# Products left in PSUM, and the router's transposes at other places in TensorE's order

**Trace summary.** How to read it: one execution, slowest core, us unless ns; L and a number is a source line. 1 busy time by engine, 2 the same in 40 slices (tenths; PEclk the granted TensorE clock), 3 DMA queues, 4 the chain that set the end, 5 groups by cost and what they waited for, 6 DMA issues and landing times.

```text
span 162.2 us, 2463 instructions
## 1 busy us (share of the span) xinstructions
PE 154.5 (95%) x904; PEld 131.0 (81%) x904; DVE 111.7 (69%) x224; ACT 67.8 (42%) x121; POOL 57.2 (35%) x50
## 2 busy tenths in 40 slices
PE   7999899899999999999999799999999999999991
PEld 2477698789897788888889488888888888888890
DVE  0878999785986756799999947917444744444453
ACT  3385775754618622474335812324222222222210
POOL 0679956469767480555467310000000000000000
PEclk9999999999999999999999999999999999999999
DMA  3976353032030003033000000000000300000003
GB/s 107 349 246 191 82 203 107 0 97 76 29 97 0 2 0 101 0 97 97 0 4 0 0 0 2 4 0 0 0 0 4 129 0 0 0 2 4 0 0 129
DMA packets 4620, 8.76 MB, mean 54 GB/s; under 512 B 768, under 2 KB 1408, under 8 KB 4608
## 3 DMA queue, kind: packets, MB, share of 16 engines
q1 hardware_dynamic: 4176, 8.34, 16.3%
q10 hardware_dynamic: 432, 0.27, 0.5%
HBM read 7.55 MB, written 1.05 MB: 53 GB/s over the span
## 4 chain that ended last, share of the span: by engine, by line
PE 65%; DVE 21%; issue 4%; ACT 4%; POOL 3%; DVEq 0%; ACTq 0%; POOLq 0%
PE z L685 36%; PE y L710 22%; DVE act L587 5%; PE z L720 4%; DVE act_lo L552 4%; DVE norm L485 2%; DVE w_lo L558 2%; POOL gated L337 2%; DVE stats L468 2%; DVE hT_lo L492 1%; ACT act_hi L388 1%; ACT silu L416 1%; POOL rstd L299 1%; PE y L627 1%; DVE x_sb L498 1%
## 5 line engine op out<-in xcount | busy, mean ns | idle before, releaser
L685 PE MATMUL z<-hT_hi,w_hi 128*128 128x512 f32 x120 | 47.4, 395 | 1.1 <-ACT hT_hi L362 0.9
L685 PE MATMUL z<-hT_hi,w_lo 128*128 128x512 f32 x120 | 47.1, 393 | 0.0
L710 PE MATMUL y<-w_hi,act_lo 128*128 128x256 f32 x152 | 43.5, 286 | 1.0 <-DVE act_lo L552 0.9
L552 DVE TENSOR_TENSOR act_lo<-act,act_hi 128x512 fp32r<-128x512 f32 x38 | 33.6, 884 | 14.8 <-ACT act_hi L388 14.5
L710 PE MATMUL y<-w_hi,act_hi 128*128 128x256 f32 x152 | 43.0, 283 | 0.0
L710 PE MATMUL y<-w_lo,act_hi 128*128 128x256 f32 x152 | 42.9, 283 | 0.0
L416 ACT ACTIVATE silu<-z 128x512 f32<-128x512 f32 x38 | 22.6, 595 | 41.1 <-PE z L685 41.1
L685 PE MATMUL z<-hT_lo,w_hi 128*128 128x512 f32 x120 | 37.3, 392 | 0.0
L289 POOL TENSOR_TENSOR w_lo<-raw,w_hi 128x768 fp32r<-128x768 f32 (+1 forms) x15 | 27.5, 1845 | 20.3 <-ACT w_hi L353 18.9
L388 ACT CAST act_hi<-act 128x512 fp32r<-128x512 f32 x38 | 23.4, 617 | 19.7 <-DVE act L587 19.4
L710 PEld LDWEIGHTS y<-w_hi,act_lo 128*128 128x128 f32 x152 | 29.0, 191 | 3.2 <-DVE act_lo L552 1.5
(11 more groups left out here) (52 smaller groups left out, 80.8 us busy)
## 6 DMA issues: line engine op xcount, KB each, us to landing
raw<-weights_dram SPq DMA_DIRECT2D x11, 384.0 KB, 3.1
raw<-weights_dram SPq DMA_DIRECT2D x8, 256.0 KB, 4.5
x_sb<-x_dram SPq DMA_DIRECT2D x4, 256.0 KB, 4.4
out_dram<-x_sb SPq DMA_DIRECT2D x2, 256.0 KB, 2.5
out_dram<-x_sb SPq DMA_DIRECT2D x2, 128.0 KB, 2.0
out_dram<-x_sb ACTq DMA_DIRECT2D x2, 128.0 KB, 2.1
consts_sb<-consts_dram SPq DMA_DIRECT2D x1, 68.0 KB, 3.7
ids_sb<-token_ids_dram ACTq DMA_DIRECT2D x1, 4.0 KB, 3.9
```

The source lines that it names most:

```text
L552: nc.vector.tensor_tensor(act_lo[:, i, :], act[:, i, :], act_hi[:, i, :].bitcast(F32), ALU.subtract)\
L685: return nc.tensor.matmul(bank[:], w[b][:, c, cols], tokens[:, h, k, :], **flags)
L710: last = nc.tensor.matmul(o, a[:, q % BUFFERS, rows], w[b][:, c, wd], start=(first and j == 0), stop=(c == CHUNKS[b] - 1 and j == 2), skip ...
```

**Old kernel.**

- median of 3 runs: 164.85 us (164.64 to 165.0)
- profiled execution: 164.04 us, span 162.2 us
- TensorE matmul busy: 154.5 us (95%), granted clock 0.999
- VectorE, ScalarE, GpSimd busy: 111.7, 67.8, 57.2 us
- chain that ended last: PE 65%, DVE 21%, issue 4%, ACT 4%, POOL 3%

**Computes.**

```python
def block0(h, token_ids, W):                    # 4 experts of 256, chosen by the token's id
    for e in range(4):
        y = (silu(h @ W[e].T) * (h @ W[e].T)) @ W[e]        # gate, up and down share W
        out = where(expert(token_ids) == e, y, out)
def block1(h, Wg, W1, W2, W3):                  # 8 experts of 176, best two by router score
    top_s, top_i = top_k(h @ Wg.T, 2); w = onehot-weighted softmax(top_s)
    for e in range(8):
        y += w[..., e] * ((silu(h @ W1[e].T) * (h @ W2[e].T)) @ W3[e].T)
x = x + block0(layernorm(x), ids, ctx)
x = x + block1(layernorm(x), Wg, W1, W2, W3)
```

**Change tried.** In block 0 `act` is written over the step's z bank in PSUM instead of an SBUF buffer, so the bank comes free with `act_lo` instead of `act`. In block 1 the gated product is written over the second z bank, `act` reads it there and stays in SBUF, and the two banks come free with `act`. At the first step of block 1, VectorE makes the last step's `act_lo` before the gated product. In the table, half 0's score transposes go from step 16's slot 0 to step 15's slot 1, its gate transposes from step 17's slot 0 to step 16's slot 1, half 1's score matmuls from step 23's slot 0 to its slot 1, and the inverse deviation of block 0's half 1 one step later.

```diff
@@ -77,18 +77,18 @@
 STAGES = {
     "sum": (None, 1, 2),
     "statistics": (None, 2, 3),
-    "inverse_deviation": (1, 3, 4),
+    "inverse_deviation": (2, 3, 4),
     "normalise": (4, 3, 4),
     "transpose_tokens": ((7, 0), (6, 0), (6, 1)),
     "tokens_hi": (7, 5, 6),
     "tokens_lo": (6, 4, 6),
-    "scores": (None, (7, 0), (7, 0)),
+    "scores": (None, (7, 0), (7, 1)),
     "score_rows": (None, 7, 7),
-    "transpose_scores": (None, (8, 0), (8, 0)),
+    "transpose_scores": (None, (7, 1), (8, 0)),
     "best_two": (None, 7, 8),
     "tanh": (None, 7, 8),
     "softmax": (None, 7, 8),
-    "transpose_gates": ((3, 0), (9, 0), (10, 1)),
+    "transpose_gates": ((3, 0), (8, 1), (10, 1)),
     "gates_out": (2, 8, 9),
 }
 
@@ -241,6 +241,10 @@
 
             return [z[q % 4]] if STEPS[q][0] == 0 else z[2 * (q % 2):2 * (q % 2) + 2]
 
+        def act_place(q):
+
+            return z_banks(q)[0][:] if STEPS[q][0] == 0 else act[:, q % BUFFERS, :]
+
         def tiles_of(h):
             return range(h * HALF_TILES, (h + 1) * HALF_TILES)
 
@@ -385,7 +389,7 @@
                 if q >= BUFFERS:
 
                     act_e.wait_ge(down_done, q - BUFFERS + 1)
-                nc.scalar.copy(act_hi[:, q % BUFFERS, :], act[:, q % BUFFERS, :]).then_inc(act_hi_done, 1)
+                nc.scalar.copy(act_hi[:, q % BUFFERS, :], act_place(q)).then_inc(act_hi_done, 1)
 
             def spread_gates(h):
 
@@ -549,7 +553,7 @@
 
                     dve.wait_ge(down_done, q - BUFFERS + 1)
                 i = q % BUFFERS
-                nc.vector.tensor_tensor(act_lo[:, i, :], act[:, i, :], act_hi[:, i, :].bitcast(F32), ALU.subtract)\
+                nc.vector.tensor_tensor(act_lo[:, i, :], act_place(q), act_hi[:, i, :].bitcast(F32), ALU.subtract)\
                     .then_inc(act_lo_done, 1)
 
             def weight_lo(b, c):
@@ -568,23 +572,26 @@
             statistics(0, 1, x_sb)
             for q, (b, h, c) in enumerate(STEPS):
                 i = q % BUFFERS
+                if q == FIRST[1, 0]:
+
+                    act_low(q - 1)
                 if b == 1:
 
                     dve.wait_ge(up_done, q + 1)
                     if c == 0:
 
                         dve.wait_ge(gate_done, ln_no(b, h) + 1)
-                    nc.vector.tensor_tensor(gated[:, i, :], gate[:, h, :], z_banks(q)[1][:], ALU.mult)\
+                    nc.vector.tensor_tensor(z_banks(q)[1][:], gate[:, h, :], z_banks(q)[1][:], ALU.mult)\
                         .then_inc(gated_done, 1)
-                if q >= 1:
+                if q >= 1 and q != FIRST[1, 0]:
                     act_low(q - 1)
 
                 dve.wait_ge(gated_done, q + 1)
                 if b == 1:
 
                     dve.wait_ge(silu_done, q + 1)
-                factor = z_banks(q)[0][:] if b == 0 else silu[:, i, :]
-                nc.vector.tensor_tensor(act[:, i, :], gated[:, i, :], factor, ALU.mult).then_inc(act_done, 1)
+                factors = (gated[:, i, :], z_banks(q)[0][:]) if b == 0 else (z_banks(q)[1][:], silu[:, i, :])
+                nc.vector.tensor_tensor(act_place(q), *factors, ALU.mult).then_inc(act_done, 1)
                 for piece in SPLIT_AT.get(q, ()):
                     if piece in VECTOR_LO:
                         weight_lo(*piece)
@@ -671,14 +678,14 @@
                 wait_lo(pe, b, c)
 
                 if q >= len(z) and b == 0:
-                    pe.wait_ge(act_done, q - len(z) + 1)
+                    pe.wait_ge(act_lo_done, q - len(z) + 1)
                 elif b == 1 and q < FIRST[1, 0] + 2:
 
-                    pe.wait_ge(act_done, 2 * q - FIRST[1, 0] - 2)
+                    pe.wait_ge(act_lo_done, 2 * q - FIRST[1, 0] - 2)
                 elif b == 1:
 
-                    pe.wait_ge(silu_done, q - 1)
-                    pe.wait_ge(gated_done, q - 1)
+
+                    pe.wait_ge(act_done, q - 1)
                 for m, bank in enumerate(z_banks(q)):
                     def product(w, tokens, k, **flags):
                         cols = slice((m * KD + k) * P, (m * KD + k + 1) * P)
```

**Estimate beforehand.** TensorE was taken to bound the kernel, busy 154.5 of 162.2 us. Minus 1.0, 0.3 and 0.4, plus 0.8 and 0.4, gave about minus 0.5 us: 164.3 us, range 163.0 to 165.4.

**After the run.** Run time went down by 1.2%.

The changed kernel took 162.38 us (median; 162.35 to 163.43), the kernel before on the same chip 164.75 us: a ratio of the means of 0.9877, 95% interval 0.9829 to 0.9926. On a second chip the pair was 162.23 against 164.19 us, again 0.9877 (0.9858 to 0.9897). So the change makes the kernel about 2.0 us faster. The profiled executions are 162.40 us (span 160.6) against 164.04 us (span 162.2).

The account below looks back on a forecast made before the run.

Parts of the forecast that it names:

- The mechanism: VectorE's products of two SBUF operands stretch while GpSimd works (act 2.32 us); with one operand in PSUM they stay near 0.68.
- the scores' wait for hT_lo: Half 1's score matmuls waited 1.03 us for VectorE; placed behind a down product they should not wait: minus 1.0 us.
- the wait near 51 us: TensorE's wait for act_lo near 51 us, claimed to go entirely: minus 0.3 us.
- the wait near 20 us: TensorE's wait for act_lo near 20 us, claimed to give perhaps 0.4 of its 0.6 us.
- the wait of the score transposes: At the change of blocks, half 0's score transposes wait for their rows from ScalarE: plus about 0.8 us.
- step 17's wait for step 15's act_lo: At the change of blocks, up of step 17 waits for act_lo until about 63.0, TensorE ready at 62.6: plus 0.4 us.
- the diff reaches little else: Beyond TensorE's idle 0.71 us (16 to 24), 0.27 (48 to 56) and 1.03 (88 to 96), little can move.
- The strongest case for slower: Routing delays step 15's act_lo 1.5 us more, relief near 20 us misses TensorE: about 166.2 us; chance of slower 0.2.

**Why the prediction was wrong.**

The forecast was 0.5 us faster; measured were 2.0 us. The main cause of the measured gain is that TensorE lost four stretches of waiting, worth 3.13 us by the starts of its instructions, while the change cost 1.14 us at the change of blocks and 0.26 us at 31 us. Two of the four, 1.47 us, were waits for block 0's act_lo, near 20 and 51 us, which went with block 0's act in PSUM (the new table alone took some 0.45 us off the first). Two, 1.66 us, stood in block 1, and half 0's earlier router ended them. Neither half of the change suffices. On one chip the placement in PSUM with the old table took 165.39 us, the new table with all products in SBUF 163.63 us, both together 162.23 us, and the kernel before 164.19 us. Of the placement, block 0's counts: without it the kernel took 163.6 us, without block 1's 162.45 us. (hT_hi and hT_lo are the rounded part and the rest of a half's transposed tokens; "up" and "down" of a step are its two matrix products.)

- **The mechanism was right.** The forecast said that VectorE's operations with two SBUF operands stretch while GpSimd works and stop doing so with one operand in PSUM. Near 20 us act_lo went from 1.78 to 0.68 us under the same overlap with GpSimd.
- **The step that failed: the price of a removed wait.** The forecast took waits at the idle time that the profile shows, 1.0 us for the scores' wait for hT_lo and 0.3 us for the wait near 51 us, and the wait near 20 us at only 0.4 of its 0.6 us, without a reason. By the starts of the same instructions before and after, these three were worth 1.28, 0.50 and 0.97 us, 2.75 where the forecast had 1.7. A fourth idle time, 0.14 us in front of up of step 18, was not in the forecast and was worth 0.38. The reason is in the rows: matmuls without a wait overlap, as the profile draws them. Before, the token transposes ended at 51.37 us, and step 11's down product began 0.27 later; after, they ended at 50.80, and it began 0.24 earlier. The wait cost both:

```profile
50.33 1.04 PE L641 MATMUL y<-consts_sb,norm 128*128 128x128 f32 x8
51.64 0.39 PE L710 MATMUL y<-w_hi,act_lo 128*128 128x256 f32 x1 [0.27 <-DVE act_lo L552]
```

```profile
49.77 1.03 PE L648 MATMUL y<-consts_sb,norm 128*128 128x128 f32 x8
50.56 0.36 PE L717 MATMUL y<-w_hi,act_lo 128*128 128x256 f32 x1
```

The right price stood in the trace of before: from up of step 4 to up of step 5, across the wait near 20 us, it was 3.79 us, and from there to up of step 6, without a wait, 2.82 us: 0.97 less. The Trainium skill ("Trainium Kernel Development and Optimization", Performance Expectations) warns that matmul busy time is a bad measure of how close a kernel is to roofline, because matmuls are pipelined. Idle time, read here from the same rows, came out too small.

- **The costs at the change of blocks were right.** The forecast put 0.8 us on the wait of the score transposes (half 0's router scores) for ScalarE and 0.4 us on step 17's wait for step 15's act_lo. The trace shows 0.63 us of idle time for the first and none for the second. By the starts the first cost 0.79 us: from step 12's down product through the transposes to up of step 16 it was 2.55 us, where before the same work took 1.42 and 0.34. For the second, act_lo ended at 61.82 us and up of step 17 began at 61.97, 0.71 us after the gate transposes in front of it, where before the next work had followed such transposes after 0.35 us. The whole stretch cost 1.14 us, against the 1.2 forecast.
- **One gain was credited to the wrong cause.** The forecast gave the end of the wait for hT_lo to the new place of half 1's scores. With the scores put back into their old place the change still had no such wait (162.6 us), and neither had the new table alone with the scores put back (163.34 us). There VectorE began block 1 at 64.04 us, not 65.70, because half 0's gates came earlier, and that is enough. What the placement in PSUM would do to this wait by itself is open.
- **The wait at 31 us was left out.** The forecast said that the diff reaches little else, yet it reaches TensorE's wait for hT_hi at up of step 8. From up of step 5 to there it was 10.09 us before, 9.35 with the placement alone (the wait of 0.59 gone), and 10.35 with the change (a wait of 0.85). So the placement gave 0.74 us, and the inverse deviation, moved one step later, took 1.0. With that row put back the stretch took 9.34 us and the kernel 161.82 us (ratio to the kernel before 0.9823, interval 0.98 to 0.9846, against the change's 0.9877, interval 0.9858 to 0.9897). This omission cost 0.26 us and worked against the waits that were priced too low.
- **The strongest case for slower, a step 17 held by the routing, did not come**, but it lay near: with the placement alone and the old order, step 17 waited 2.67 us for the act_lo behind the routing, and the kernel took 165.39 us.
- **What is left.** From up of step 4 to the last down product the change gave 1.74 us in the first pair of traces and 1.87 in the second; the medians differ by 2.0 to 2.4. Ahead of step 4 executions vary. The first gate transposes began at 8.24 us in one trace of the kernel before and at 8.80 in another. In two traces, of 164.64 and 163.29 us, TensorE waited 1.3 us for step 0's act_lo, behind two small VectorE operations of 1.3 us each beside GpSimd; these executions were the longest of their kernels. What decides this was not tried.

**What to carry to other kernels.**

Price a wait on a pipelined engine by the distance between the starts of two instructions with and without it, not by the idle time shown: here a shown 0.27 us was worth 0.50. The distance without it can often be read from the next step of the same trace, where nothing waits. Put one operand of a VectorE product in PSUM where GpSimd works at the same time, and then check what the longer-held bank waits for: placement and order were worth +1.2 and -0.6 us alone and -2.0 together. A wait that moves when it is removed needs other work in its place: copying the score rows earlier gave 162.09 us, and a down product put into the gap as well 161.31.

**Not expected of the hardware.**

The forecast counted on products of two SBUF operands alone. VectorE's norm, which reads one large tensor, collides too: two of them took 2.74 us beside two GpSimd products of 2.59 us, 1.53 us beside one of 1.29 us, and 0.73 us where no gated product ran (at 45.93 us after the change). So do operations on a few numbers: the variance of 128x4 took 1.33 us beside GpSimd's gated products and 0.16 us where none ran (at 44.57 us after the change). GpSimd's own products became shorter as well, from 1437 to 1327 ns in block 0, and its weight subtractions from 1845 to 1699 ns.
